# Two spectral convolution layers on one core: the stage between the forward and the inverse transform, rebuilt around pairs of frequencies

**Profile.** One profiled execution on the slowest core, in us unless ns is written; L12 is line 12 of the kernel. 1 busy time (PEld: TensorE's weight loads), 2 busy tenths in 40 slices (PEclk: granted clock), 3 DMA queues, 4 the chain that ended last, 5 costly groups with the idle time before them and its releaser, 6 DMA issues.

```text
span 1195.3 us, 23710 instructions
## 1 busy us (share of the span) xinstructions
PE 997.6 (83%) x9050; PEld 581.2 (49%) x9050; DVE 736.6 (62%) x1289; ACT 294.5 (25%) x592; POOL 9.5 (1%) x6
## 2 busy tenths in 40 slices
PE   5799999999995969998999987788778777887770
PEld 1144444443353959998555544444444444444340
DVE  2988989899893054452777765465555644654460
ACT  1244434344352024442121211112111011111000
POOL 0000000000000010000000000000000000000000
PEclk9999999999996969997898988878879768778875
DMA  9999999999947035550599999999999999999997
GB/s 383 403 383 403 383 376 418 386 396 416 381 205 158 3 104 162 167 163 1 207 401 424 423 427 427 426 427 424 423 418 377 427 405 399 427 409 403 424 411 320
DMA packets 89669, 410.07 MB, mean 343 GB/s; under 512 B 7200, under 2 KB 42144, under 8 KB 42400
## 3 DMA queue, kind: packets, MB, share of 16 engines
q1 hardware_dynamic: 89632, 409.54, 85.6%
HBM read 275.29 MB, written 134.22 MB: 343 GB/s over the span
## 4 chain that ended last, share of the span: by engine, by line
DMA 52%; PE 24%; DVE 14%; SPq 5%; issue 2%; ACT 0%; DVEq 0%
DMA out<-ring 34%; DMA ring<-in_x 16%; DVE arena L808 11%; PE banks L539 6%; PE banks L598 4%; SPq L295 3%; PE banks L522 3%; PE banks L493 3%; PE banks L584 2%; PE banks L370 2%; DMA arena<-in_L_conv_w_imag 2%; SPq L337 2%; DVE ring L994 1%; PE banks L386 1%; PE banks L528 1%
## 5 line engine op out<-in xcount | busy, mean ns | idle before, releaser
L994 DVE TENSOR_TENSOR ring<-ring,banks 128x512 f32<-128x512 f32 x512 | 321.6, 683 | 261.3 <-DMA ring<-in_x 147.0
L598 PE MATMUL banks<-z,back 64*128 64x512 f32 x1024 | 354.7, 750 | 104.4 <-DVE ring L994 93.3
L808 DVE BATCH_NORM_STATS2 arena<-ring 128x6 f32<-128x512 f32 x512 | 305.3, 679 | 45.5 <-DMA ring<-in_x 45.5
L370 PE MATMUL banks<-ring,early 128*34 128x512 f32 x1024 | 243.6, 603 | 28.5 <-DMA ring<-in_x 28.4
L598 PEld LDWEIGHTS banks<-z,back 64*128 64x128 f32 x1024 | 139.9, 220 | 185.7 <-DVE ring L994 135.6
L584 PEld LDWEIGHTS banks<-back,qs 64*34 64x34 f32 x4096 | 133.2, 118 | 109.1 <-issue 108.2
L766 ACT COPY z<-banks 128x512 f32<-128x512 f32 x128 | 75.0, 586 | 435.6 <-PE banks L584 435.6
L584 PE MATMUL banks<-back,qs 64*34 64x64 f32 x4096 | 153.3, 231 | 0.6 <-ACT qs L758 0.6
L370 PEld LDWEIGHTS banks<-ring,early 128*34 128x34 f32 x1024 | 64.7, 112 | 152.4 <-issue 106.3
L641 ACT COPY arena<-banks 98x512 f32<-98x512 f32 x128 | 73.7, 589 | 149.6 <-PE banks L370 149.6
L539 PE MATMUL banks<-arena 128*64 128x64 f32 (+3 forms) x1088 | 70.1, 223 | 0.0
(11 more groups left out here) (92 smaller groups left out, 369.2 us busy)
## 6 DMA issues: line engine op xcount, KB each, us to landing
ring<-in_x SPq DMA_DIRECT2D x240, 1024.0 KB, 15.3
out<-ring SPq DMA_DIRECT2D x128, 1024.0 KB, 20.6
arena<-in_L_conv_kernel_re SPq DMA_DIRECT2D x34, 256.0 KB, 2.9
arena<-in_L_conv_kernel_im SPq DMA_DIRECT2D x34, 256.0 KB, 3.2
arena<-in_L_conv_w_real SPq DMA_DIRECT2D x1, 2304.0 KB, 15.5
arena<-in_L_conv_w_imag SPq DMA_DIRECT2D x1, 2304.0 KB, 25.9
early<-in_early_c SPq DMA_DIRECT2D x1, 710.0 KB, 11.8
back<-in_back_c SPq DMA_DIRECT2D x1, 256.0 KB, 24.5
```

Of the source, the lines that this page charges most:

```text
L370: last = nc.tensor.matmul(banks[half * HALF:half * HALF + HB, t % 4], row_basis[:, ht], xs[:, t // 2, ht, half, (t % 2) * WT:(t % 2 + 1) * ...
L598: nc.tensor.matmul(banks[:, 4 + t % 4, :], inverse_basis("rows", half, ht * P, P), zv[half * HALF:half * HALF + KROWS, j % 2, w_at:w_at + ...
L808: last = nc.vector.bn_stats(bnv[:, hf, g, :], xpos[:, hf, g])
L994: v.tensor_tensor(dst, dst, banks[:, 4 + t % 4, :].rearrange("p (w c) -> p w c", c=C), ALU.add).then_inc(added, 1)
```

**Timings so far.**

| what | value |
| --- | --- |
| time, median of 3 runs | 1194.47 us (1193.3 to 1195.38) |
| profiled execution, its own time | 1197.16 us |
| span of its profile, granted TensorE clock | 1195.3 us, 0.881 |
| busy: PE / PEld / DVE / ACT / POOL | 997.6 / 581.2 / 736.6 / 294.5 / 9.5 us |
| moved by DMA | 410.07 MB, 343 GB/s over the span |
| chain that ended last | DMA 52%, PE 24%, DVE 14%, SPq 5% |

**Computes.**

```python
def layer0(x, w):                    # x: (8, 256, 256, 64), w: (64, 64, 12, 12) complex
    x_ft = fft2(x as (b, c, h, w))[:, :, :12, :12]
    out_ft = einsum('bcmn,comn->bomn', x_ft, w)
    return real(ifft2(out_ft padded with zeros))

def layer1(X, kernel):               # kernel: (32, 17, 64, 64) complex
    Xf = rfftn(X, axes=(h, w), norm='forward')
    Yf[:, :16, :17]  = einsum('xyij,bxyj->bxyi', kernel[:16],  Xf[:, :16, :17])
    Yf[:, -16:, :17] = einsum('xyij,bxyj->bxyi', kernel[-16:], Xf[:, -16:, :17])
    return irfftn(Yf, s=(h, w), norm='forward')

def gn(v):                           # 32 groups of 2 channels, over h, w and the group
    return (v - mean) / sqrt(var + 1e-5)

x = x + layer0(gn(x), w)
x = x + layer1(gn(x), kernel)
```

**Modification.**

- First layer: its weights come in four pieces of 16 output channels, in eight transfers instead of two, and GpSimd (five copies) and VectorE (three copies) pack them, so that the 128 x 64 matrix of a frequency lies contiguous. The layer runs in six chunks of 24 frequencies, and the statistics of the second normalisation are added up chunk by chunk.
- Second layer: 16 steps, each with two rows of 17 frequencies (1,088 KB of weights in four transfers); GpSimd or ScalarE and VectorE regroup the weights, TensorE transposes them 17 times (128 x 128). Now the images' coefficients, in four signed variants of eight images for two frequencies, are the stationary matrix (128 x 64) and the weights of two frequencies are what streams (128 columns), into two halves of the output partitions in turn. GpSimd builds the variants with the second normalisation's factor in them; the rows with real and imaginary part exchanged come by small transfers.
- Results: each step's result, with the first layer's added to it, is written to a buffer in the device's memory (five transfers, of 256-byte runs), and each image's inverse coefficients are read back from there, one image ahead, and reordered by copies. The transposes and the combining on VectorE (`bases`, `turn_basis`) that did this before, once per image, go.

```diff
-CHUNK = 16
-CHUNKS = MODES // CHUNK
-KG = CHUNK // 4
...
+CHUNKS = MR - 1
+ROWS = NR
+XW = NR * C
+VAR = 4
+TGROUPS = [range(a, min(a + 4, ROWS)) for a in range(0, ROWS, 4)]
+TBANKS_FIRST, TBANKS = (0, 1, 0, 1, 0), (0, 1, 2, 3, 7)
+ACT_GROUPS, DVE_GROUPS = (0, 1, 2), (3, 4)
+KK = 4
+Q_DMAS = 5
+YM = 2
+YC = YM * M0
+YCHUNKS = M0 // YM
+YKK = M0 // 4
+W0_PIECES = 4
 WIDE = 4
-QG = 8
-QGROUPS = -(-HB // QG)
+QG = 16
+QGROUPS = C // QG
...
-            sp.wait_ge(turned, B * GROUPS)
-            for rows, w in ((slice(0, C), w_re), (slice(C, P), w_im)):
-                sp.dma_start(w0v[rows], w.rearrange("c o m n -> c o (m n)")).then_inc(w0_loaded, 16)
-            def load_k(k, i):
-                for ri in range(2):
-                    src = k_dram[ri][k] if isinstance(k, int) else \
-                        k_dram[ri][bass.ds(k, 1)].rearrange("k p g ej -> p (k g) ej")
-                    sp.dma_start(rawv[:, i, :, ri].rearrange("p g e j -> p g (e j)"), src).then_inc(k_loaded[i], 16)
-            sp.wait_ge(y0_done, 5)
-            load_k(0, 0)
-            load_k(1, 1)
-            with sp.Fori(1, CHUNKS // 2) as kk:
-                for i in range(2):
-                    sp.wait_ge(regrouped_act, (kk - 1) * 2 + i + 1)
-                    sp.wait_ge(regrouped_dve, (kk - 1) * 2 + i + 1)
-                    load_k(2 * kk + i, i)
+            for i in range(W0_PIECES):
+                if i == 0:
+                    sp.wait_ge(turned, B * GROUPS)
+                    sp.wait_ge(cols_done, B * COLUMN_PIECES)
+                elif i >= 2:
+                    sp.wait_ge(packed_pool, 2 * (i - 1))
+                for rows, w in ((slice(0, C), w_dram[0]), (slice(C, P), w_dram[1])):
+                    sp.dma_start(w0_rawv[rows, i % 2], w[i]).then_inc(w0_loaded[i], 16)
+            def load_k(c):
+                for x, rows in zip(frequencies(c), (slice(0, HALF), slice(HALF, P))):
+                    for ri in range(2):
+                        sp.dma_start(rawv[rows, c % 2, ri].rearrange("p t j -> p (t j)"), k_dram[ri][x]
+                                     ).then_inc(k_loaded[c % 2], 16)
+            def swap(j):
+                xmw = xm[:, :].rearrange("p (x w) -> p x w", w=NR * B)
+                for to, of in ((slice(0, C), slice(C, P)), (slice(C, P), slice(0, C))):
+                    if j == 0:
+                        sp.dma_start(xswv[to, 0, 0], xm[of, 0:2 * NR * B]).then_inc(swapped[0], 16)
+                        sp.dma_start(xswv[to, 0, 1].rearrange("p (x w) -> p x w", x=2),
+                                     xmw[of, MR - 1:MX:MX - MR]).then_inc(swapped[0], 16)
+                    else:
+                        a, e = 2 * j, MX - 2 * j - 1
+                        src = xm[of, :].rearrange("p (x w) -> p x w", w=NR * B)
+                        sp.dma_start(xswv[to, j % 2, 0], src[:, a:a + 2].rearrange("p x w -> p (x w)")
+                                     ).then_inc(swapped[j % 2], 16)
+                        sp.dma_start(xswv[to, j % 2, 1], src[:, e:e + 2].rearrange("p x w -> p (x w)")
+                                     ).then_inc(swapped[j % 2], 16)
+            def write_q(c):
+                sp.wait_ge(q_out, c + 1)
+                for m, k, tile in (((0, 0, 0), (MR - 1, 1, 1)) if c == 0 else ((c, q_buffer(c)[0], q_buffer(c)[0]),)):
+                    for i in range(4):
+                        src = qov[k][32 * i:32 * i + 32, 0:KK * 2 * C].rearrange("p (kk n o) -> p kk n o", kk=KK, n=2)
+                        dst = q_write[:, i:NR - 1:4, m]
+                        sp.dma_start(dst, src[:, :, i % 2]
+                                     ).then_inc(q_written[k], 16)
+                    sp.dma_start(q_write[:, NR - 1, m], qov[k][tile * HALF:tile * HALF + VAR * B, KK * 2 * C:]
+                                 ).then_inc(q_written[k], 16)
+            def load_q(b):
+                for q in range(2):
+                    for r in range(2):
+                        sp.dma_start(q0[q * NR:(q + 1) * NR, r * MR * C:(r + 1) * MR * C],
+                                     q_read[2 * q + r, bass.ds(b, 1)].rearrange("b n mo -> (b n) mo")).then_inc(q_loaded, 16)
+            sp.wait_ge(y0_done, 2)
+            load_k(0)
+            sp.wait_ge(y0_done, 3)
+            load_k(1)
+            sp.wait_ge(dve_mix, AFTER["dc1"])
+            swap(0)
+            sp.wait_ge(dve_mix, AFTER["conj1"])
+            swap(1)
+            for c in range(CHUNKS):
+                if c + 2 < CHUNKS:
+                    if c < 2:
+                        sp.wait_ge(regrouped_pool, c + 1)
+                    else:
+                        sp.wait_ge(regrouped_act, c - 1)
+                        sp.wait_ge(regrouped_dve, c - 1)
+                    load_k(c + 2)
+                if c % 2 and c + 3 < CHUNKS:
+                    sp.wait_ge(s_built, c + 1)
+                    swap((c + 3) // 2)
+                if c:
+                    write_q(c - 1)
+            write_q(CHUNKS - 1)
+            sp.wait_ge(pads_cleared, 1)
+            for k, uses in ((0, 1 + CHUNKS // 2), (1, CHUNKS // 2)):
+                sp.wait_ge(q_written[k], uses * Q_DMAS * 16)
+            load_q(B - 1)
+            sp.wait_ge(first_q_stored, QGROUPS // 2)
+            sp.wait_ge(q_stored, QGROUPS // 2)
+            load_q(0)
...
-            def image(k, b, again):
+            def image(k, b, again, more_q):
                 for s in range(SLOTS):
                     write_out(b, s, k)
                     if again and s >= 2:
                         sp.wait_ge(stored[s - 2], k * 32 + 32)
                         load_x(k, s - 2)
+                if more_q:
+                    sp.wait_ge(q_stored, (k + 1) * QGROUPS + QGROUPS // 2)
+                    load_q(k + 1)
                 if again:
                     for s in (SLOTS - 2, SLOTS - 1):
                         sp.wait_ge(stored[s], k * 32 + 32)
                         load_x(k, s)
...
@@ -480,99 +589,129 @@
             nc.tensor.matmul(banks[:, 5, B:2 * B], const("spread", G), gsum[0:G], start=True, stop=True
                              ).then_inc(pe_mix, 1)
-            pe.wait_ge(dve_mix, AFTER["staged0_dc"])
-            for t in range(3):
-                nc.tensor.matmul(banks[:, t, 0:48 * B], const("minus_j"), xs0f[:, t * 48:(t + 1) * 48, 0, :],
-                                 start=True, stop=True).then_inc(pe_mix, 1)
-            pe.wait_ge(w0_loaded, 32)
-            for t in range(5):
-                f0, f1 = t * 32, min(t * 32 + 32, L0)
-                pe.wait_ge(act_mix, 2 + (f1 - 1) // 48)
-                for f in reversed(range(f0, f1)):
-                    a = max(f0, f - WIDE + 1)
-                    last = nc.tensor.matmul(banks[0:C, 3 + t, (a - f0) * 2 * B:(f + 1 - f0) * 2 * B], w0v[:, :, f],
-                                            xs0f[:, a:f + 1], start=True, stop=True)
+            swap_j = const("minus_j")
+            for t, name in enumerate(("staged0_dc", "staged1", "staged2")):
+                pe.wait_ge(dve_mix, AFTER[name])
+                for to, of in ((slice(0, C), slice(C, P)), (slice(C, P), slice(0, C))):
+                    last = nc.tensor.matmul(banks[to, t, 0:48 * B], swap_j[of, to], xs0f[of, t * 48:(t + 1) * 48, 0, :],
+                                            start=True, stop=True)
+                last.then_inc(x0_turned, 1)
+            def y0_chunk(t):
+                pe.wait_ge(x0_stored, (YC * (t + 1) - 1) // 48 + 1)
+                if t >= 2:
+                    pe.wait_ge(y0_stored, t - 1)
+                for f in reversed(range(YC)):
+                    a = max(0, f - WIDE + 1)
+                    last = nc.tensor.matmul(banks[0:C, 4 + t % 2, a * 2 * B:(f + 1) * 2 * B], w0v[:, t * YC + f],
+                                            xs0f[:, t * YC + a:t * YC + f + 1], start=True, stop=True)
                 last.then_inc(y0_done, 1)
-            pe.wait_ge(y0_stored, 3)
-            pe.wait_ge(dve_mix, AFTER["y0_b"])
...
-            def prepare(k, i, reused):
-                pe.wait_ge(regrouped_act, k + 1)
-                pe.wait_ge(regrouped_dve, k + 1)
-                if reused:
-                    pe.wait_ge(kt_act, k - 1)
-                    pe.wait_ge(kt_dve, k - 1)
-                for e in range(2):
-                    for g in range(KG):
-                        last = nc.tensor.transpose(banks[:, 2 * i + e, g * P:(g + 1) * P], raw2v[:, i, g, e, :],
+                for v, name in enumerate(("place_re", "place_conj")):
+                    src = y0v[:, t % 2, ::-1, 0, v * B:(v + 1) * B] if t else y0v[:, 0, 1:2, 0, v * B:(v + 1) * B]
+                    last = nc.tensor.matmul(banks[:, 6 + t % 2, YC * B:YC * B + (YM if t else 1) * B], const(name, C), src,
+                                            start=(v == 0), stop=(v == 1))
+                last.then_inc(yh_done, 1)
+            def turn_y0(t):
+                pe.wait_ge(y0_staged, t + 1)
+                if t:
```

(317 more changed lines are left out.)

293 lines of the change are left out of this document (104 added, 189 removed).

**Outcome.**

| | before | changed |
| --- | --- | --- |
| time, median | 1194.82 us | 1266.3 us (1263.84 to 1270.51) |
| span of the profile, granted TensorE clock | 1195.3 us, 0.881 | 1261.7 us, 0.801 |
| end of the second layer's last product | 547.8 us | 525.9 us |
| issue of the first store | 576.5 us | 568.4 us |
| from there to the end | 618.8 us | 693.3 us |

What follows compares the result with a forecast made beforehand. The prediction took the middle to delay the first store and transfers to bound the back stage behind it. Savings of 12 + 16 - 5 = 23 us gave 1171 us, range 1152 to 1192.

Steps and rivals of the forecast that it cites:

- the price of reading the coefficients back: Back stage: reading the coefficients back adds some 2 MB to a stage bound by transfers, 5 us at its rate.
- The round trip at "about equal cost": Last product to first addition, 35 us before: the round trip through memory replaces combining and transposing at about equal cost.
- The second layer's earlier begin: First layer and the short steps after it (23.2 us to about 14): together the second layer begins some 12 us earlier.
- The packed matrices: First layer's products: packing brings 32 us to about 20, from 111 ns an instruction; contiguous matrices take 62 ns.
- Loading and packing in pieces: First layer's weights: later request, pieces and GpSimd copies probably give back 5 to 10 us of the packing gain.
- The second layer's own time: Second layer: 16 steps at 5.8 us take 93 us, against 109 for 34 chunks before; 16 us saved.
- the lower of the two figures forecast: Second layer, 18 double-width products of a step: 2.2 us if the partition halves run side by side, 4.4 if not.
- The strongest way to the other side: Middle: GpSimd's packing and variants or many small transfers take over, 8 us a step, 1218 us; slower had chance 0.10.
- an attractive rival: Back stage, rival from the experiments: reads hold up SyncE's queue, 16 us of issue per image; own queue gives about 1192 us.
- time saved in the middle arriving almost whole at the end: Whole kernel: the middle delays the first store, transfers bound the stage behind it, so its savings reach the end almost whole.

**Why the prediction was wrong.**

**Main cause.** The changed kernel takes 1266.3 us, 71 us more than before, because it reads each image's inverse coefficients back with transfers of 17 rows, and such a transfer runs on one of the 16 DMA engines. Alone, the four reads of an image, 0.29 MB together, took 12.6 us, at 24 GB/s and 6.2% of the engines' share. In the back stage, which goes image by image from the first store to the end, all engines are busy with loads and stores that use all of them (before: 420 GB/s at full share), so the busiest engine sets the pace: an image went from 81.6 to 94.1 us, and with six such images the stretch from the first store to the end from 618.8 to 693.3 us. By the two traces the middle ended 21.9 us earlier, the step from its last product to the first store took 13.8 us more and the back stage 74.5 us more: 66.4 us in all. With nothing changed but the split of these reads, 16 rows in one transfer and the 17th in another, the kernel took 1192.4 us. With nothing added to the kernel before but reads of 17 rows whose data no one uses, it took 1274.7.

The Trainium skill, "DMA: Bandwidth & Descriptors", section "Why a DMA increments its semaphore by 16 and not by 1", states that a DMA is spread over the largest number of engines up to 16 that divides, on both its sides, the size of the slowest dimension that is longer than 1; its example of 127 partitions, a prime number as 17 is, gives one engine. The trace agrees: 6.2% of 16 engines for 17 rows, and 2.5 us instead of 12.6 for the last transfer of the first set once the rows come as 16 and 1.

**The step that failed: the price of reading the coefficients back.** The prediction counted bytes: some 2 MB in a stage bound by transfers, 5 us at the stage's rate. The bytes were about right and the stage was bound by transfers, but the stage's rate belongs to transfers that use all engines. One image's 0.29 MB cost 0.7 us by the rate of 420 GB/s and 12.5 us on one engine. For six images the term was +75 us, not +5.

**The round trip at "about equal cost" failed for the same reason.** From the last product to the first store the kernel before needed 28.7 us, the changed one 42.5, 12.6 of them the first read of coefficients, on one engine. (The 35 us that the prediction gave ran to an addition on the chain of waits, not to the first one, which comes at 573.5 us.) With each read split into 16 rows and one, the same step took 32.7 us.

**The second layer's earlier begin was nearly right, as a sum.** 12 us were forecast; the first product came at 428.6 us instead of 440.1, 11.5 earlier:

```profile
428.61 2.52 PE L666 MATMUL banks<-arena 128*64 128x128 f32 x36
```

2.0 of them come from the earlier request for the weights. Counted from that request, the second layer began 9.4 us earlier than before, and 8.0 and 8.7 in the traces of two variants that keep this middle and only read the coefficients in another way. The packed matrices were as fast as foreseen (60 ns an instruction, 62 forecast). Loading and packing in pieces took 2.6 to 4.2 us more in the three traces than the one big load; 5 to 10 were forecast to be given back there.

**The second layer's own time was nearly right.** 93 us were forecast and 97.3 measured (428.6 to 525.9), 107.7 before. The 18 products of a step, each in two instructions for the two halves of the partitions, take 2.25 us where the granted clock is 1.00 (the last line below), the lower of the two figures forecast. What bounds a step is seen in the chain of waits of the changed kernel, between two groups of products (start us, us, what):

```profile
506.72 2.80 PE banks L666 x36
...
510.02 0.28 DVE arena L1134
...
512.23 0.43 SPq L399
...
512.76 0.47 SPq L373
...
514.56 5.63 DMA arena<-in_L_conv_kernel_im
...
520.21 1.11 ACT arena L873
...
521.60 2.05 PE banks L654 x17
523.64 2.25 PE banks L666 x36
```

The loads of later weights (L373) stand in SyncE's queue behind the writes of results (L399), which wait for the products. So the chain goes from products by copy, issue of writes, issue of loads, landing and regrouping to the transposes of a later step. Between its two groups of 36 the timeline of TensorE has two more that are not on the chain (start us, us, what):

```profile
511.44 2.31 PE L666 MATMUL banks<-arena 128*64 128x128 f32 x36
...
518.05 2.31 PE L666 MATMUL banks<-arena 128*64 128x128 f32 x36
```

So one round of the chain, 16.9 us, holds three steps. 17 transposes and 18 products take 4.3 us of a step that lasts 6.1 on average.

**The strongest way to the other side was the wrong one.** Slower was given a chance of 0.10 by GpSimd's packing or the many small transfers of the middle, at 8 us a step. A step took 6.1 us, and the middle ended 21.9 us earlier than before (17.0 and 16.3 in the two variants with the same middle; 28 were forecast). The danger was in four transfers an image in the back stage, which the prediction had costed by bytes.

**What an attractive rival would have got wrong.** SyncE's queue shows some 16 us of issue for the four reads of an image, which looks like a queue held up by slow issue. But the kernel before shows 20.6 us of issue for six loads at the same place, without loss, and with the reads issued from ScalarE's queue, in 1.41 us for the four, an image still took 92.9 us and the changed kernel 1256.0. The Trainium skill, "DMA: Bandwidth & Descriptors", section "Issuing engines are not separate DMA queues", states that transfers run on the same 16 engines whichever engine issues them; the 92.9 us agree.

**What stays open.** With each read split into 16 rows and one, the first store comes 13 us earlier than before (563.5 against 576.5 us) and the stretch behind it takes 8 us longer (626.9 against 618.8), so that the rebuilt middle is worth next to nothing in the end (0.998, interval 0.996 to 1.0001). The prediction started from time saved in the middle arriving almost whole at the end; here, of 13 us, some 2 arrive by the medians (1192.37 against 1194.39) and 4.9 by the two traces. By the rate of 420 GB/s the bytes read back would explain 0.7 us, an estimate, of the 1.6 us by which an image is longer; whether the rest comes from coefficients that arrive late was not tried.

**What to carry to other kernels.**

Cost a small transfer by the engines it uses, not by its bytes: look in the trace at its rate and share when it is alone. In a stage that keeps all DMA engines busy, a transfer on one engine costs about its full duration, here 12.5 us an image from one queue and 11.3 from another; give it an outer dimension of 16, even if a remainder then needs a transfer of its own.

**What was not expected of the hardware.**

That a read of 0.29 MB holds up an image's 33.5 MB of loads and stores for nearly its whole length: the back stage's rate fell from 420 to 360 GB/s, and for some microseconds after a set of reads to 20 to 82 GB/s, though in those slices less than two tenths of the 16 engines' time was used. And that this holds from another queue as well: an image took 92.9 us with the reads on ScalarE's queue, 94.1 on SyncE's.
